# Four-layer graph network: layer 0 messages in runs of 256 edges, four partial sums in the outer stages, weights loaded by ScalarE in the summing stage

## The edit

Preparing: loads and stores of tiles of 125 partitions are made in two parts, of 112 and 13 partitions, and the weights are no longer loaded or scaled there. Spreading: a step takes two runs of 256 edges of one dst tile in place of four of 128, two neighbouring edges to a partition, with one key load and one record load for each run; there are 416 runs in 208 steps in place of 808 in 202. The last full round of the loop is written out behind it. Summing: ScalarE issues the weight loads, then scales them. Outer stages: the vector sums go to four partial sums, one for each group of 32 output partitions, in place of two; they are copied out in two copies in place of four and added by three matmuls with shifted identities in place of two.

```diff
+CUTS = (slice(0, 112), slice(112, EP))
+GF = 2 * P
+WB = GE // GF
+NW = -(-((E + NT * (GF - 1)) // GF) // WB) * WB
+NS = NW // WB
...
 # prepare_edges, SyncE
-                    sp.dma_start(a16[:, q % 2, :, :],
...
+                    for cut in CUTS:
+                        sp.dma_start(a16[cut, q % 2, :, :], attr[cut, q * PC:(q + 1) * PC, :])\
+                            .then_inc(a16_loaded[q % 2], 16)
...
-                for lay in layers:
-                    for tile, w in lay["chunks"].values():
...
-                                sp.dma_start(tile[ui * VP:(ui + 1) * VP, a, :, :], src[:, a])\
...
-                    sp.dma_start(by_place[:, q * PC:(q + 1) * PC, :], piece[:, q % 2, :, :])\
-                        .then_inc(piece_stored[q % 2], 16)
+                    for cut in CUTS:
+                        sp.dma_start(by_place[cut, q * PC:(q + 1) * PC, :], piece[cut, q % 2, :, :])\
+                            .then_inc(piece_stored[q % 2], 16)
...
 # spread_stage
-                for q in range(JB):
-                    e = sp.value_load(erow[0:1, bass.ds(JB * i + q, 1)], min_val=0, max_val=TOTAL - P)
-                    sp.dma_start(recs[:, u, q, :], rec[bass.ds(e, P), :]).then_inc(rec_loaded[u], 16)
+                for w in range(WB):
+                    e = sp.value_load(erow[0:1, bass.ds(WB * i + w, 1)], min_val=0, max_val=TOTAL - GF)
+                    sp.dma_start(recs[:, u, 2 * w:2 * w + 2, :],
+                                 rec[bass.ds(e, GF), :].rearrange("(p j) w -> p j w", j=2)).then_inc(rec_loaded[u], 16)
...
-                    act.dma_start(keyb[:, u % SK, q, :],
-                                  net.dst_row[bass.ds(e, P), :].rearrange("n o -> o n").broadcast_to([P, P]))\
+                    act.dma_start(keyb[:, u % SK, w, :],
+                                  net.dst_row[bass.ds(e, GF), :].rearrange("n o -> o n").broadcast_to([P, GF]))\
...
-                dve.tensor_tensor(hotT[:, s, :, :], keyb[:, s, :, :],
-                                  own[:, bass.ds(JB * i, JB)].unsqueeze(2).broadcast_to([P, JB, P]), ALU.is_equal)\
+                dve.tensor_tensor(hotT[:, s, :, :].rearrange("p (w j) n -> p w j n", j=2),
+                                  keyb[:, s, :, :].rearrange("p w (n j) -> p w j n", j=2),
+                                  own[:, bass.ds(WB * i, WB)].unsqueeze(2).unsqueeze(3).broadcast_to([P, WB, 2, P]),
+                                  ALU.is_equal)\
...
 # collect_stage
+        @block.scalar
+        def _(act):
...
+                            act.dma_start(tile[ui * VP:(ui + 1) * VP, a, :, :], src[:, a])\
+                                .then_inc(weights_loaded, 16)
...
+            act.wait_ge(weights_loaded, 16 * n)
+            for lay in layers:
+                for ap, factor in lay["scales"]:
+                    last = act.activation(ap, ap, ACT.Copy, scale=factor)
...
 # outer_schedule
-            second = [(4 * k + 2 * vi + uu, w["sv"][:, 2 * b + uu, vi, :], ("cd"[uu], k))
+            second = [(4 * k + 2 * vi + uu, w["sv"][:, 2 * b + uu, vi, :], (k, (6 * vi + 3 * uu + k) % 4))
                       for vi in range(2) for uu in range(2) for k in range(3)]
...
-            first = [(2 * v + uu, w["vs"][:, ub + uu, v, :], ("cd"[uu], k)) for v in range(4) for uu in range(2)]
+            first = [(2 * v + uu, w["vs"][:, ub + uu, v, :], (k, (2 * v + uu) % 4)) for v in range(4) for uu in range(2)]
...
 # outer_stage
-                    where[s, ("c", k)] = (uv_ps[s][V0 * k:V0 * (k + 1), 0, :], ("v", k))
-                    where[s, ("d", k)] = (uv_ps[s][V0 * (k + 1):V0 * (k + 2), 1, :], ("v", k + 1))
+                    for q in range(4):
+                        h, rows = (k - q) % 3, slice(V0 * q, V0 * (q + 1))
+                        where[s, (k, q)] = uv_ps[s][rows, h, :] if h < 2 else us_ps[s][rows, GN:2 * GN]
...
-                    mm(x_ps[:, D * h + S0:D * (h + 1)], usum[:, 1, n], net.ident[:, 0:VD], stop=False)
-                    last = mm(x_ps[:, D * h + S0:D * (h + 1)], usum[:, 2, n], net.ident[:, V0:P], start=False)
+                    for part, k in ((2, 0), (3, 1), (1, 2)):
+                        last = mm(x_ps[:, D * h + S0:D * (h + 1)], usum[:, part, n], net.gather_k[:, k, :],
+                                  start=(k == 0), stop=(k == 2))
...
-                copy(usum[:, 0, :], us_ps[u][:, 0:GN])
-                copy(usum[0:VD, 1, :], uv_ps[u][0:VD, 0, :])
-                copy(usum[V0:2 * V0, 2, :], uv_ps[u][V0:2 * V0, 1, :])
-                copy(usum[2 * V0:P, 2, :], uv_ps[u][2 * V0:P, 1, :]).then_inc(usum_ready, 1)
+                copy(usum[:, 0:2, :], us_ps[u][:, :].rearrange("p (a n) -> p a n", a=2))
+                copy(usum[:, 2:4, :], uv_ps[u][:, :, :]).then_inc(usum_ready, 1)
```

More of the change, by code:

```diff
@@ L26 @@
 assert NI % SL == 0 and EP * EC == E
[L27 to L30, removed]
+GF = 2 * P
+WB = GE // GF
+NW = -(-((E + NT * (GF - 1)) // GF) // WB) * WB
+NS = NW // WB
+STEPS = {GE: 2, GF: -(-NW // P)}
+ER = (NW - E // GF) * GF // P
 TOTAL = E + ER * P
@@ L97, in constants @@
     net.merge = net.sb("merge", [P, S0])
+    net.gather_k = net.sb("gather_k", [P, 3, VD])
     with net.stage() as c:
@@ L121, in _ @@
             dve.memset(net.eps[:, :], EPS)
+            dve.memset(net.gather_k[:, :, :], 0.0)
             dve.memset(pad[BW][:, :, :], 0.0)
@@ L138, in _ @@
                 dve.tensor_copy(net.merge[half, :], net.ident[half, half])
+            for h in range(3):
+                for q in range(4):
+                    rows, k = slice(q * V0, (q + 1) * V0), (q + h) % 3
+                    dve.tensor_copy(net.gather_k[rows, h, k * V0:(k + 1) * V0], net.ident[rows, rows])
         @block.sync
@@ L148, in _, with prepare_edges @@
             sp.wait_ge(pads_stored, 16 * len(net.pads) + 16)
-def prepare_edges(net, ins, rec_dst, scheds, layers, fills, first, tab):
+def prepare_edges(net, ins, rec_dst, scheds, first, tab):
     nc = net.nc
@@ L252, in _ @@
                 for t in keys:
-                    sp.dma_start(key_i[t][:, :], ins[t].rearrange("(p c) -> p c", p=EP)).then_inc(keys_loaded[t], 16)
+                    for cut in CUTS:
+                        sp.dma_start(key_i[t][cut, :], ins[t].rearrange("(p c) -> p c", p=EP)[cut, :])\
+                            .then_inc(keys_loaded[t], 16)
                 for dst, src in first["plain"]:
@@ L257, in _ @@
                              ins["dst"].rearrange("(p c) -> p c", p=E // 400)).then_inc(row_stored, 16)
-                sp.dma_start(a4[:, :, :], ins["edge_attr_4"].rearrange("(p c) k -> p c k", p=EP)).then_inc(a4_loaded, 16)
+                for cut in CUTS:
+                    sp.dma_start(a4[cut, :, :], ins["edge_attr_4"].rearrange("(p c) k -> p c k", p=EP)[cut, :, :])\
+                        .then_inc(a4_loaded, 16)
                 load_piece(0)
                 load_piece(1)
-                n = 0
-                for lay in layers:
-                    for tile, w in lay["chunks"].values():
[L264 to L267, removed]
-                                sp.dma_start(tile[ui * VP:(ui + 1) * VP, a, :, :], src[:, a])\
[L269 to L273, removed]
                 schedule("src")
@@ L284, in _ @@
                 for s in range(2):
-                    sp.wait_ge(piece_stored[s], 16 * NQ // 2)
-                sp.wait_ge(weights_loaded, 16 * n)
+                    sp.wait_ge(piece_stored[s], 32 * NQ // 2)
                 sp.wait_ge(row_stored, 16)
-            n_weights = sum(UP * (w.shape[0] // UP) for lay in layers for _, w in lay["chunks"].values()) \
-                + sum(len(lay["plain"]) for lay in layers)
             @block.scalar
@@ L308, in _ @@
                         .then_inc(tab_ready, 1)
-                act.wait_ge(keys_loaded["src"], 16)
-                act.wait_ge(keys_loaded["dst"], 16)
-                act.wait_ge(a4_loaded, 16)
+                act.wait_ge(keys_loaded["src"], 32)
+                act.wait_ge(keys_loaded["dst"], 32)
+                act.wait_ge(a4_loaded, 32)
                 act.wait_ge(placed, 1)
@@ L316, in _ @@
                     if q >= 2:
-                        act.wait_ge(piece_stored[q % 2], 16 * (q // 2))
+                        act.wait_ge(piece_stored[q % 2], 32 * (q // 2))
                     act.activation(to[:, :, 0], key_i["dst"][:, cols], ACT.Copy)
@@ L384, in places @@
                     s = {k: v[:, :] for k, v in m[t].items()}
-                    dve.wait_ge(keys_loaded[t], 16)
+                    dve.wait_ge(keys_loaded[t], 32)
                     step(dve.tensor_scalar(bin_i[:, :], key_i[t][:, :], int(math.log2(P)), None, ALU.logical_shift_right))
@@ L435, in windows @@
                     step(dve.scalar_tensor_tensor(w["step_e"], step_no[:, 0:H], float(G), w["sums"], ALU.mult, ALU.add))
-                    if G == P:
-                        step(dve.tensor_scalar(w["sums"], w["step_t"], float(NT), float(P), ALU.is_ge, ALU.mult))
```

(103 more changed lines are left out.)

14 lines of the change are left out of this document (5 added, 9 removed).

## The computation

```python
# message of an edge: features of node col, scaled by the edge's attributes
xj0, xj1 = split(node_features[col])               # 64 scalars, 32 x 3
msgs = merge(tp(xj0, xj1, e0, e1) + lin(xj0, xj1)) # bilinear in node and edge
agg = segment_sum(msgs, row, num_segments=N)       # sum per node
# update of a node: every product of a node feature and a summed feature
u0 = einsum('nu,nv,uvw->nw', x0, a0, w000) + einsum('nuk,nvk,uvw->nw', x1, a1, w110)
u1 = einsum('nu,nvk,uvw->nwk', x0, a1, w011) + einsum('nuk,nv,uvw->nwk', x1, a0, w101)
out = node_features + merge(u0 + x0 @ lu0, u1 + x1 @ lu1)
```

## Where the time went without the edit

| what | value |
|---|---|
| time, median of three runs | 7382.81 us |
| profiled execution, own time / span | 7402.12 us / 7399.8 us |
| busy, share of the span: PE, PEld, DVE | 72%, 42%, 71% |
| busy, share of the span: ACT, POOL | 26%, 48% |
| granted TensorE clock, mean | 0.904 |
| DMA | 690.32 MB, 93 GB/s over the span |
| window 0 to 415 us (preparing): DVE busy / DMA share | 253.96 us / 0.22 |
| window 415 to 1590 us (spreading): POOL, PE, DVE busy | 788.96, 776.62, 771.00 us |
| window 1590 to 2080 us (summing): PE busy / DMA share | 344.71 us / 0.65 |
| window 2080 to 2750 us (first outer stage): DVE busy on products | 541.46 us |

### Profiler output for the unedited kernel

The page is one execution under the profiler, slowest core; times in us unless marked ns, Lnnn a source line. Parts: engine busy times, 40 slices in busy tenths (PEclk is TensorE's granted clock), DMA queues, the critical chain, the costliest instruction groups (busy, mean ns, idle before and its releaser), DMA issues. The chain is left out here.

```text
span 7399.8 us, 119664 instructions
## 1 busy us (share of the span) xinstructions
PE 5293.5 (72%) x24788; PEld 3090.9 (42%) x24789; DVE 5258.4 (71%) x11105; ACT 1925.2 (26%) x6579; POOL 3530.0 (48%) x3458
## 2 busy tenths in 40 slices
PE   5046666657778888888888677777698866666666
PEld 3012222236644445555555455555444433333334
DVE  9446666665568888999984555555488888778774
ACT  1112222210001113433332233233111124444443
POOL 0046666640000006777771677777200047777772
PEclk9998999889989999999996899999899988888886
DMA  2234454447733223333343233333523223222234
GB/s 53 79 92 127 125 128 123 126 127 200 198 117 98 89 77 80 87 88 86 88 81 53 70 78 77 77 77 77 79 95 101 98 64 78 74 75 77 74 76 61
DMA packets 799464, 690.32 MB, mean 93 GB/s; under 512 B 413149, under 2 KB 709451, under 8 KB 799079
## 3 DMA queue, kind: packets, MB, share of 16 engines
q0 software_dynamic: 165504, 342.48, 18.4%
q1 hardware_dynamic: 513764, 289.72, 14.9%
q10 hardware_dynamic: 119952, 55.46, 3.4%
HBM read 553.81 MB, written 111.19 MB: 90 GB/s over the span
## 5 line engine op out<-in xcount | busy, mean ns | idle before, releaser
L947 POOL DMA_INDIRECT e_rows<-table,e_far x2640 | 2729.8, 1034 | 2947.6 <-ACT e_far L958 2149.2
L1178 PE MATMUL e_agg_ps<-e_msg,e_hot 128*128 128x385 f32 (+1 forms) x3520 | 1436.5, 558 | 583.6 <-DVE e_msg L1087 471.2
L1178 PEld LDWEIGHTS e_agg_ps<-e_msg,e_hot 128*128 128x128 f32 x3520 | 720.0, 215 | 1205.7 <-issue 902.3
L756 POOL DMA_INDIRECT made<-sp_made,sp_place x808 | 798.5, 988 | 794.1 <-DVE sp_made L727 541.7
L623 PE MATMUL sp_row_ps<-tab,sp_hotT 128*128 x1616 | 776.8, 617 | 545.4 <-DVE sp_hotT L701 523.2
L1172 PE MATMUL e_agg_ps<-e_msg,e_hot 128*128 128x288 f32 x1760 | 655.9, 458 | 196.5 <-DVE e_msg L1067 177.6
L623 PEld LDWEIGHTS sp_row_ps<-tab,sp_hotT 128*128 128x128 f32 x1616 | 314.6, 211 | 1007.0 <-issue 1006.9
L1620 DVE TENSOR_TENSOR n_odd<-n_xrep,n_arep 128x3072 f32<-128x3072 f32 (+1 forms) x260 | 539.1, 2073 | 139.1 <-PE n_uv_ps L1357 92.7
L1620 DVE TENSOR_TENSOR n_even<-n_xrep,n_arep 128x2048 f32<-128x2048 f32 x260 | 593.8, 2284 | 54.5 <-DMA n_xrep<-n_flat 54.4
L1072 DVE TENSOR_TENSOR e_prod<-e_rows,e_recs 128x384 f32<-128x384 f32 x660 | 401.7, 664 | 220.9 <-DMA e_rows<-table,e_far 218.8
L1167 PE MATMUL e_agg_ps<-e_rows,e_hot 128*128 128x160 f32 x1760 | 434.2, 331 | 140.0 <-DMA e_rows<-table,e_far 123.5
(11 more groups left out here) (315 smaller groups left out, 7673.3 us busy)
## 6 DMA issues: line engine op xcount, KB each, us to landing
e_recs<-made SPq DMA_DIRECT2D x220, 400.0 KB
n_xrep<-n_flat SPq DMA_DIRECT2D x520, 128.0 KB
sp_keyb<-dst_row ACTq DMA_DIRECT2D x808, 64.0 KB
e_rows<-table,e_far POOLq DMA_INDIRECT x2640
n_arep<-n_flat SPq DMA_DIRECT2D x260, 128.0 KB
e_recs<-rec_dst SPq DMA_DIRECT2D x440, 46.0 KB
sp_recs<-rec_dst SPq DMA_DIRECT2D x808, 11.5 KB
made<-sp_made,sp_place POOLq DMA_INDIRECT x808
```

What stands on the lines that cost most here:

```text
L756: pool.indirect_dma_start(made, bass.IndirectOffsetOnAxis(ap=place[:, u, q:q + 1], axis=0), to[:, u % SO, q, :], None).then_inc(stored[u % ...
L947: pool.indirect_dma_start(rows[:, u, q, :], None, table[0:NT * P, :], bass.IndirectOffsetOnAxis(ap=far[:, u, q:q + 1], axis=0))\
L1178: last = pe.matmul(agg_ps[m][:, 0:C], hot[:, m, q, :], msg[:, m, q, 0:C], start=(q == 0), stop=(q == JB - 1))
```

## Measured

Faster: a run takes 3.1% less time than it did.

The changed kernel takes 7152.84 us, the median of four runs (7130.89 to 7161.74), against 7386.59 us: a ratio of 0.9686 (95% interval 0.9663 to 0.9710). The profiled execution took 7159.9 us against 7399.8 us.

What follows compares the result with a forecast made beforehand. The stages stand one behind the other, preparing bound by SyncE's queue, spreading by GpSimd. Preparing, spreading, summing and outer stages sum as 7383 - 115 + 15 + 10 - 85 = 7208 us, range 7130 to 7290 us.

Steps and rivals of the forecast that it cites:

- Preparing: Preparing stage: bound by SyncE's queue; without the weight loads, stores begin some 100 us earlier; 115 us less.
- Spreading: Spreading stage: bound by GpSimd's scatters, four a step as before; six added steps and larger packets together cost +15 us.
- Summing: Summing stage: some 200 us of weight-load issue hidden on an idle queue, with a little contention; +10 us.
- Outer stages: Outer stages: four partial sums let more narrow matmuls overlap, cutting VectorE's waits for TensorE to free odd; -85 us.
- The forecast's own ends: Preparing stage: its end was put near 310 us in place of 430.
- the 47 us of the kernel before: Preparing stage: reading back two schedules took 47 us behind the last store, so the stage would end near 310 us.
- six more steps: Spreading stage: a step keeps its four scatters and there are six steps more, +35 us.
- the term for the waits: Spreading stage: fewer, larger packets may take part of GpSimd's 58.3 us wait for VectorE, leaving +15 us in all.
- most of this goes: Outer stages: most of VectorE's wait for odd goes, about 3.2 us for each of 26 groups, -85 us.
- The way to a slower kernel: Spreading: stride-2 comparison and two edges to a partition lengthen 208 steps by 1.1 us, 229 us; total 7457 us.

Runs made afterwards that it cites:

- 158: Kernel before with its spreading loop written out for four steps instead of eight, with four record buffers: ratio 1.0025, 7380.49 us.

## Afterwards

### Why the prediction was right in its direction, and where it missed

The 239.9 us between the two profiled executions have three causes. Preparing is 124.3 us shorter, because SyncE's queue no longer holds about 400 weight loads ahead of the edge records: with the loads alone taken out it is 113 us shorter. Spreading is 66.8 us shorter, because ScalarE no longer pauses some 4 us at each turn of its loop. The outer stages of layers 0 and 2 give another 56.8 us, because VectorE waits less for TensorE. Summing and the other five stages are 8 us longer together.

**Preparing: 115 us less was forecast, nearly independent of how the transfers are cut. Right.** It measured 124.3 us. (The forecast's own ends, 310 us in place of 430, give 120 us; the 115 is a slip.) Of the two remedies, the weights moved away and the transfers cut in two, either alone does most of it: with the weights away and the transfers whole the stage takes 315.4 us, with the weights back and the transfers cut 341.4 us, with both 304.2 us, with neither 428.5 us. So the parts do not add up (113 and 87 us): what bounds the stage next is VectorE, which has the first schedule of the edges by destination only at 259.42 us, and behind it the writing and reading back of two schedules, 36 us together. The forecast counted from the schedule's time and was too long by 6 us, as it took the read-backs at the 47 us of the kernel before. The cut adds only 11 us to moving the weights, little more than the 8 us by which runs with the same preparing stage differ. That pieces of 125 partitions move slowly shows as a 32.0% share of the DMA engines, against 84.1% with cuts of 112 and 13. The Trainium skill, "DMA: Bandwidth & Descriptors", section "Why a DMA increments its semaphore by 16 and not by 1", says that a transfer uses the largest number of engines up to 16 that divides the slowest dimension of both its sides. For 125 that gives 5 of 16, an estimate of 31%, and the trace agrees.

**Spreading: a step was forecast to stay bound by GpSimd's four scatters, six more steps to cost 35 us, and larger packets to give some of it back, +15 us in all. This is the step that failed.** It measured -66.8 us. That GpSimd is the bound holds: after the change a scatter and its gap take 1.31 us, a step 5.24 us, and the six steps cost about 31 us. The wrong part is the term for the waits: of the 58.3 us in 600 us that GpSimd waited for VectorE, larger packets were to take a part. They were 18 waits of up to 5.5 us, one or two for each turn of the loop. Behind the branch at its loop's end ScalarE's queue did nothing for 3.96 us (median), VectorE then lacked its input, and GpSimd ran dry. The 23 pauses of the stage add up to 91 us. The test that isolates it is the kernel before with only the bounds checks of ScalarE's register loads taken out: 246 records a turn instead of 310, a pause of 0.2 us, the stage 94.3 us shorter, and the whole kernel at a ratio of 0.9881. The change shortened the same loop body to 192 records by halving the key loads, as a side effect; its 66.8 us and the 31 us of the six steps make 98 us, which agrees. Without the pause neither ScalarE's issue time nor the number of its key loads mattered: with four key loads a step put back into the changed kernel (3.74 us of issue a step, 288 records a turn) the ratio was 0.9688, the change's own 0.9686.

The Trainium skill, "Runtime: NRT & Kernel Launch", section "Instruction fetch mechanics", says that a taken branch whose target lies outside a window of two pages of 256 instructions makes the engine wait for a fetch. The trace agrees in kind: the pause follows the branch, five instruction packets go with each turn, and of the bodies of 158, 192, 246, 288 and 310 records only that of 310 has both at every turn, while the others have a gap of 0.2 us and at most 3 packets in all. Whether length alone decides, or also where the body lies in its pages, no run here separates.

**Summing: 10 us more for the weight loads. Right.** It measured 4.8 us more than before; with the loads put back into preparing the stage took 461.0 us instead of 471.8.

**Outer stages: 85 us less was forecast, by taking away most of VectorE's waits for TensorE to free odd, the single buffer for half of the products. Right mechanism, too large.** It measured 56.8 us, and with two partial sums put back the two stages were 53 us longer again (703.9 and 709.7 us). The narrow matmuls did overlap: sixteen records of the 32-column weights w_vs fell from 1.92 to 1.07 us. The mis-sized term is "most of this goes": over both whole stages the waits fell from 138.5 to 81.4 us, by 57.1 us, which is the gain. The forecast took 3.2 of 5.0 us in each group from rows of layer 0 alone. What is left is at most in part the clock's. TensorE was busy for 533 us of the layer 0 stage instead of 598, and the stage's granted clock fell from 0.93 to 0.89. A block of 64-column weights, behind a stretch in which TensorE was busy for 1.80 of 4 us, took 3.31 us instead of 1.95, at a granted clock of 0.70 for its window, that is part of the time at the lower level of 1.2 GHz. The kernel before has such dips too (0.58 in one window of 4 us). But 37.0 of the 40.4 us left in layer 2 are one wait of some 3 us in each group at a granted clock of 1.00, behind transposes of the next group's inputs, which four partial sums do not shorten. How much of the missing 28 us is the clock's was not measured.

**The way to a slower kernel** that was feared, a step longer by 1.1 us through a comparison at stride 2 and two edges to a partition, did not come: the comparison takes 687 ns in both kernels.

Against the forecast spreading came out 82 us lower and the outer stages 28 us higher, the rest 11 us lower: 65 us between the profiled executions, 55 us between the median and the forecast time. The two large errors have opposite signs, and the time still fell in the range of 7130 to 7290 us. That is partly luck, since the gain in spreading had not been foreseen at all.

### What to carry to other kernels

When an engine that should be the bound waits rarely but long, count the waits against the turns of the loop and look at every engine's records behind the branch: here a rolled loop body of 310 records on one supporting engine cost 4 us a turn, and dropping its bounds checks, or merging its transfers, removed that. Put loads that a stage does not need behind the transfers that it does, and expect the gain to end where the next engine's work becomes the bound; two remedies for one queue do not add up. Before counting on a wait to go, read the work that stands behind each wait over the whole stage: only the part that the change shortens can go, and the granted clock may take some of it back.

### What the runs showed of the hardware

- A branch of ScalarE at the end of a loop of 310 records was followed by 3.96 us (median) without a record of its queue, and 65 instruction packets were moved in 13 turns. With 288, 246, 192 or 158 records it took 0.2 us, and over the whole loop at most 3 such packets were moved.
- Transfers of 125 partitions held the DMA engines at 32.0% and 128 GB/s; cut into 112 and 13 partitions they reached 84.1% and 270 GB/s, counting reads and writes.
- Matmuls of 32 output columns sent round four partial sums took 1.07 us for sixteen records, with two partial sums 1.92 us, both at a granted clock of 1.00.
